# An expert loop in which activations are transposed before the next tokens, in place of after them

### What is the reference?

```python
T, E, K, H, I = 512, 32, 8, 512, 256       # T is 2048 with the shapes used here
logits = xf @ w_cls.T
scores = softmax(logits)
_, topk_idx = top_k(scores + bias, K)      # 64 choices, 32 of them real experts
w = take_along_axis(scores, topk_idx); w = w / (w.sum(-1) + EPS) * SCALE
# buf: the tokens of each expert
gu = einsum('ech,ehf->ecf', buf, w_gate_up)   # H=512 -> 2*I=512
g, u = split(gu, 2)
act = silu(g) * u
y = einsum('eci,eih->ech', act, w_down)       # I=256 -> H=512
# y goes back to its tokens, weighed with w, and is added to x
```

### Which lines change?

In each round of the loop, on the three engines that handle both, the step for the activations of expert e-1 comes before the step for the tokens of expert e+1: transposes on TensorE, remainders on VectorE, rounded copies on ScalarE. Nothing else is changed.

```diff
@@ tensor
                 for e in range(2, NE + 1):
                     load_flag(eng, regs, e + 1)
+                    both(eng, regs, e - 1, turn_a, "m_at1")
                     both(eng, regs, e + 1, turn, "m_xt1")
-                    both(eng, regs, e - 1, turn_a, "m_at1")
                     both(eng, regs, e, up, "m_gu1")
                     both(eng, regs, e - 1, down, "m_yd1")
@@ vector
                     load_flag(eng, regs, e + 1)
+                    both(eng, regs, e - 1, a_low, "m_al1")
                     both(eng, regs, e + 1, x_low, "m_xTl1")
-                    both(eng, regs, e - 1, a_low, "m_al1")
                     w_low(e + 2, (0, 1))
                     both(eng, regs, e, act, "m_a1")
                     w_low(e + 2, (2,))
@@ scalar
                     load_flag(eng, regs, e + 1)
+                    both(eng, regs, e - 1, a_high, "m_ah1")
                     both(eng, regs, e + 1, x_high, "m_xTh1")
-                    both(eng, regs, e - 1, a_high, "m_ah1")
                     w_high(e + 2, (0, 1))
                     both(eng, regs, e, silu, "m_si1")
                     w_high(e + 2, (2,))
```

### What did one profiled run look like?

How to read it: one execution, slowest core, us unless ns; L and a number is a source line. 1 busy time by engine, 2 the same in 40 slices (tenths; PEclk the granted TensorE clock), 3 DMA queues, 4 the chain that set the end, 5 groups by cost and what they waited for, 6 DMA issues and landing times. The chain is left out here.

```text
span 946.7 us, 14619 instructions
## 1 busy us (share of the span) xinstructions
PE 904.1 (95%) x4432; PEld 739.5 (78%) x4432; DVE 770.3 (81%) x1843; ACT 500.8 (53%) x867; POOL 490.2 (52%) x395
## 2 busy tenths in 40 slices
PE   4899999999999999999998999999998999999995
PEld 3677888888888888888876888888886777877783
DVE  6988888888888888888887777777767889898882
ACT  5455555555555555555556233222322589897872
POOL 1466766677666776667661000000000778778763
PEclk9999999999999999999999999999999999999998
DMA  8011111111111111111084457544316679999963
GB/s 318 7 34 51 40 50 61 47 51 39 51 62 46 51 40 51 62 45 40 35 322 160 152 201 269 183 146 157 114 58 226 224 212 325 306 321 301 309 157 45
DMA packets 67367, 127.05 MB, mean 134 GB/s; under 512 B 12072, under 2 KB 14504, under 8 KB 65232
## 3 DMA queue, kind: packets, MB, share of 16 engines
q1 hardware_dynamic: 58144, 114.67, 34.4%
q0 software_dynamic: 9136, 11.31, 6.6%
HBM read 106.53 MB, written 32.90 MB: 147 GB/s over the span
## 5 line engine op out<-in xcount | busy, mean ns | idle before, releaser
L615 POOL TENSOR_TENSOR a_t<-a_t 128x512 f32<-128x512 f32 x80 | 105.0, 1312 | 98.2 <-DVE a_t L378 98.2
L624 POOL TENSOR_TENSOR a_fQ<-a_fQ,a_den 128x512 f32<-128x512 f32 x64 | 87.9, 1374 | 71.9 <-DVE a_den L416 71.9
L213 PE MATMUL a_PQ<-w_h,a_xT_h 128*128 128x512 f32 x384 | 106.7, 400 | 9.4 <-DVE w_l L365 9.4
L1093 POOL TENSOR_SCALAR r_vr<-r_mv 128x1 f32<-128x1 f32 x16 | 8.4, 525 | 197.4 <-DVE r_mv L918 197.4
L1240 POOL DMA_INDIRECT m_xg<-xn2d,si x64 | 87.9, 1373 | 37.4 <-DVE m_xg L1377 17.8
L802 PE MATMUL r_PY<-w_h,r_o_h 128*128 128x512 f32 x256 | 105.4, 412 | 0.0
L213 PE MATMUL a_PQ<-w_l,a_xT_h 128*128 128x512 f32 x384 | 104.3, 394 | 0.0
L213 PE MATMUL a_PQ<-w_h,a_xT_l 128*128 128x512 f32 x384 | 103.9, 393 | 0.0
L802 PE MATMUL r_PY<-w_h,r_o_l 128*128 128x512 f32 x256 | 100.8, 394 | 0.0
L412 DVE CUSTOM_DVE_ANT_0 a_m<-a_fQ,a_z 128x128 f32<-128x128 f32 x256 | 100.4, 444 | 0.0
L802 PE MATMUL r_PY<-w_l,r_o_h 128*128 128x512 f32 x256 | 100.1, 391 | 0.0
(11 more groups left out here) (190 smaller groups left out, 2270.9 us busy)
## 6 DMA issues: line engine op xcount, KB each, us to landing
oT<-a_o SPq DMA_DIRECT2D x64, 256.0 KB, 2.4
v_l<-in_wgu SPq DMA_DIRECT2D x32, 512.0 KB, 5.5
raw<-in_wgu SPq DMA_DIRECT2D x24, 512.0 KB, 5.5
v_l<-oT SPq DMA_DIRECT2D x11, 1024.0 KB, 6.8
v_l<-in_wd SPq DMA_DIRECT2D x16, 512.0 KB, 7.6
raw<-in_wd SPq DMA_DIRECT2D x12, 512.0 KB, 7.4
v_h<-oT SPq DMA_DIRECT2D x5, 1024.0 KB, 6.3
out<-r_x SPq DMA_DIRECT2D x18, 256.0 KB, 2.0
```

Of the source, the lines that this page charges most:

```text
L213: last = eng.matmul(bank[:, :], a[:, k, :], w[:, 4 * i + k, :], start=s == 0 and k == 0, stop=s == 2 and k == 3)
L615: eng.tensor_tensor(t1[:, r % 2, :], t1[:, r % 2, :], t2[:, r % 2, :], ALU.add).then_inc(sm["xr"], 1)
L624: eng.tensor_tensor(q, q, den[:, n % 2, :].unsqueeze(2).broadcast_to([P, 4, P]), ALU.mult).then_inc(sm["fs"], 1)
```

### What were the times without the change?

| | |
|---|---|
| median of 3 runs | 948.63 us (947.89 to 949.31) |
| the profiled execution's own time, and its span | 948.63 us, 946.7 us |
| PE busy | 904.1 us, 95% |
| DVE, ACT, POOL busy | 770.3 us (81%), 500.8 us (53%), 490.2 us (52%) |
| stretch 780 to 800 us: PE, DVE, ACT, POOL busy | 19.74, 19.06, 18.24, 16.65 us |
| the same stretch: granted TensorE clock, DMA share | 1.00, 0.98 |
| indirect stores to `out` (one per tile of an expert) | 39 for 32 experts |

### What was predicted before the run?

The prediction took TensorE, VectorE and ScalarE as nearly balanced and coupled by the expert loop; 22 to 25 times 0.3 us, about 7 us, less weight-copy slack, more before two-tile experts, gave 954.5 us, range 949.8 to 959.5.

### Faster or slower?

New time over old: 1.0098, so slower.

The changed kernel takes 958.33 us (957.64 to 958.46) against 948.97 us of the kernel before in the same session: ratio 1.0098, 95% interval 1.0083 to 1.0114, so 9.4 us slower. The profiled execution took 956.62 us, with a span of 954.7 us against 946.7 us.

What follows compares the result with a forecast made beforehand.

Steps and rivals of the forecast that it cites:

- The token transposes cover the end of the activation product: TensorE, one-tile expert: 0.60 us of token transposes hid nearly all the activation delay; moved, about 0.54 us idle against 0.22 us.
- The weight copies start 0.6 us later: ScalarE: the two weight copies, behind the tokens' rounded copy, start 0.6 us later; VectorE's remainders and next activation product follow.
- 0.3 us for 22 to 25 experts: Expert loop: each one-tile expert takes 0.3 us more; 22 to 25 such experts make about 7 us, less weight-copy slack.
- Rounds with two tiles do not change: Expert loop: experts with two tiles have their first activation ready in time and should not change.
- VectorE alone sets the pace, and the time stays at 948.6 us: Rival: idle time only changes its place in TensorE's round, kernel stays at 948.6 us; chance of same 0.17.

### Why was the prediction right, with a step that was not?

**The cause.** With the activations first, the token transposes, ScalarE's rounded copy of them, the two weight copies behind it, and VectorE's weight remainders come one after another between one activation product and the next. That loop lasts 5.57 us, and rounds of one-tile experts lasted 5.57 us three times running; over the 18 one-tile rounds compared the mean went from 5.15 to 5.68 us. One extra ScalarE copy within the loop, ahead of the weight copies, holds them back by 0.31 us and gave 964.85 us; the same copy outside the loop, behind them, gave 958.30 us, as much as the changed kernel without it (958.33 us). Part of the loop is 0.29 us by which TensorE goes on late behind the activation transposes.

**Direction and total: right.** I forecast 954.5 us in a range of 949.8 to 959.5 us, slower; it took 958.33 us. The loss was 9.4 us where 5.9 us was forecast. That the total still fell within the range is partly luck: the loss of a round was taken too small and the number of rounds too large.

**"The token transposes cover the end of the activation product": right in kind.** Moved behind, they leave TensorE waiting: its weight load for the activation transposes waited 13.0 us in 19 places, against 3.5 us in 8. I had read this off as 0.54 us of idle time. In a round of 5.57 us TensorE loses 0.62 us against the 4.95 us that the forecast took for a round without a stall, in two parts. The activation transposes come 0.33 us late: the last group of the down product starts at 772.24, what follows it starts 0.46 us later where nothing is waited for, and they start at 773.03. The token transposes then come 0.51 us behind them (773.03 to 773.54), while in a round without a wait they come 0.22 us behind (827.06 to 827.28). The forecast had no term for this second part of 0.29 us.

**"The weight copies start 0.6 us later": right in kind, a little too large.** Compared in one round of each kernel, they went from 1.11 to 1.72 us behind the end of the activation product. But before, this distance was not fixed: over six products it went from 1.26 to 1.76 us on average, 0.50 us later. The forecast added the full 0.60 us of the token copy, while the next ScalarE instruction starts 0.49 us behind the copy's start. The Trainium skill ("Perfetto Trace Analysis", section Tensor Engine Instruction (MATMUL, LD_WEIGHTS)) calls the execution queues of ScalarE, VectorE and GpSimd strictly first in, first out; the traces agree, since with TensorE's order alone changed an activation copy whose input was ready by about 774.9 us ran at 776.13 us, behind the token copy.

**"0.3 us for 22 to 25 experts": the terms that were mis-sized.** Against the same 4.95 us, a one-tile round was 0.20 us longer before (0.22 us forecast) and 0.73 us longer with the change (0.54 us forecast). So each lost 0.53 us and not 0.3 us. Of the 0.73 us, 0.62 us is the loop of 5.57 us; the rest lies in rounds of 5.63 to 6.10 us. The longest of these are the three in which the next expert has two tiles to transpose. The prediction had said that such rounds lose more; whether they do is not shown, as they took 5.21 to 5.32 us before when counted from the first transposes of a round, but 5.38 to 5.61 us from activation transposes to activation transposes. The number of rounds was too high the other way: a two-tile expert gives slack to two rounds, the one that multiplies it up and the one that multiplies it down, so of 26 rounds compared 18 and not 22 or more lost time. 18 times 0.53 us is 9.6 us. The two errors partly cancelled.

**"Rounds with two tiles do not change": right, or nearly.** The 8 of them took 57.5 us before and 57.3 us after, counted from the first transposes of a round; between activation transposes it is 56.8 and 57.3 us.

**"VectorE alone sets the pace, and the time stays at 948.6 us": did not happen.** VectorE's busy time moved from 770.3 to 772.3 us while the kernel lost 9.4 us; VectorE now waits for the token copy in 18 places (6.9 us) where it had waited in 6 (4.5 us).

**The two halves of the change.** TensorE's order alone took 963.23 us, ScalarE's and VectorE's alone 950.08 us, both together 958.33 us. The change on TensorE is what puts the token transposes into the loop; putting the activations first on ScalarE and VectorE as well then takes the activation copy (0.27 us) out of it, so that the loss is 9.4 us and not 15.1 us. With the tokens' copy moved behind the weight copies and their remainder behind the activation product, TensorE's new order cost 4.65 us (952.78 against 948.13 us). What holds that kernel above the old one is not isolated: its trace shows token transposes that wait for the bank under the late remainder (2.2 us in 9 places) and late resumption behind the activation transposes (7.2 us in 19 places), and neither was tried alone.

### What carries over to other kernels?

When engines are nearly balanced and coupled in a software pipeline, follow one product to the same product of the next round, through the queues as well as the data: the sum of those steps is the least a round can last, and a change costs what it adds to that sum beyond the slack, which need not be the idle time read off one engine before the change. If the rounds turn out equal to a hundredth, look for such a loop. Work that has been ready for long (here the next weights) can be held up in a queue behind work that is only just being made. But taking it out of there is worth nothing while the same work stands in the loop at another place: with the tokens' copy and remainder moved behind the weight splits the kernel still took 957.76 us, and only with the remainder moved behind the activation product too did it fall to 952.78 us. Count rounds, not items, when the slack of a large item reaches into the next round.

### What was not expected of the hardware?

TensorE resumed slowly behind a wait. In each of the 19 places of the changed kernel where its weight load had waited for the activation product, the profile puts idle time on "issue" ahead of the token transposes, 5.9 us in all, about 0.3 us each, and the distance between the two groups of transposes was 0.51 us and not 0.22 us. In the other seven rounds there, where TensorE did not wait (that of 827.06 us is one), it shows none. The kernel before has it too, one group later: 3.3 us in 12 places ahead of the up product. There it came behind both groups of transposes and did not hold up the token transposes; in the changed kernel it lies in the loop. Without its 0.29 us the loop would be 5.28 us by the same sum (an estimate from the distances above), so it may be half of the loss or more; no run took it out.

Between the two groups lies a branch on the number of tiles, and on its one-tile side a wait for, and a count on, the semaphore of the absent second tile. The Trainium skill ("Advanced Engine Details and Errata", section Control Flow Timing) gives about 108 ns for a compare-and-branch and 51 ns for an unconditional one. The traces do not part the branch from the rest, and no run without the branch was made.
